# Recommender tower on one core: four table buffers instead of three, with the loads asked for in another order

**Profiler page.** The page is one execution under the profiler, slowest core; times in us unless marked ns, Lnnn a source line. Parts: engine busy times, 40 slices in busy tenths (PEclk is TensorE's granted clock), DMA queues, the critical chain, the costliest instruction groups (busy, mean ns, idle before and its releaser), DMA issues.

```text
span 123.4 us, 3514 instructions
## 1 busy us (share of the span) xinstructions
PE 95.1 (77%) x1472; PEld 78.1 (63%) x1472; DVE 65.8 (53%) x178; ACT 62.1 (50%) x145; POOL 77.1 (62%) x80
## 2 busy tenths in 40 slices
PE   4922999594879989296988097999679948678793
PEld 4922768382758657073876076999579928677691
DVE  0065448755798884769059707942496140583212
ACT  0009172919799691949138807832484302572121
POOL 3877888878888888877878787877777750000000
PEclk9996579999999999999999965799999995899999
DMA  1899884858576799842112122221212210000000
GB/s 46 175 266 214 204 243 138 227 161 216 147 230 183 189 233 255 213 153 90 56 48 68 44 72 56 61 59 52 61 51 65 54 64 0 5 8 4 6 0 0
DMA packets 6147, 13.63 MB, mean 110 GB/s; under 512 B 2198, under 2 KB 2458, under 8 KB 6004
## 3 DMA queue, kind: packets, MB, share of 16 engines
q1 hardware_dynamic: 3828, 8.69, 26.1%
q0 software_dynamic: 2304, 4.72, 15.1%
HBM read 13.28 MB, written 0.00 MB: 108 GB/s over the span
## 4 chain that ended last, share of the span: by engine, by line
POOL 60%; issue 19%; PE 8%; DMA 5%; DVE 2%; SPq 2%; POOLq 1%
POOL rows L314 60%; PE hid L370 3%; PE gram L363 2%; DMA rows<-in_tbl_dram,idx 2%; SPq L290 2%; DMA pairs<-stage 2%; DMA idx<-in_ids_dram 1%; DVE pairs L193 1%; PE hid L388 1%; PE acc L370 1%; POOLq L95 1%; DVE stage L195 1%; PE tp L396 1%; PE tp L352 0%; DVE h L482 0%
## 5 line engine op out<-in xcount | busy, mean ns | idle before, releaser
L314 POOL DMA_INDIRECT rows<-in_tbl_dram,idx x72 | 76.2, 1058 | 22.7 <-issue 21.6
L334 PE MATMUL acc<-onehot,high 125*128 125x512 f32 x72 | 29.2, 434 | 12.9 <-issue 5.1
L497 DVE TENSOR_SCALAR onehot<-wanted,rownum 125x512 fp32r<-125x512 int32 x63 | 26.0, 482 | 8.2 <-DMA wanted<-in_ids_picked_dram 8.2
L334 PEld LDWEIGHTS acc<-onehot,high 125*128 125x128 f32 x72 | 13.8, 201 | 20.4 <-ACT onehot L577 6.8
L341 PE MATMUL acc<-onehot,low 125*128 125x512 f32 x72 | 26.3, 412 | 0.0
L193 DVE COPY pairs<-gram 27x64 f32<-27x64 f32 x64 | 13.8, 216 | 14.4 <-PE gram L363 13.5
L363 PE MATMUL gram<-embT 128*27 128x26 f32 x1024 | 15.0, 202 | 7.4 <-issue 3.8
L363 PEld LDWEIGHTS gram<-embT 128*27 128x27 f32 x1024 | 12.7, 115 | 10.1 <-issue 8.7
L193 ACT COPY pairs<-gram 27x64 f32<-27x64 f32 x64 | 13.1, 205 | 11.3 <-PE gram L363 10.3
L501 DVE TENSOR_TENSOR low<-table,high 125x1024 fp32r<-125x1024 f32 x9 | 11.1, 1229 | 13.3 <-ACT high L564 13.3
L564 ACT CAST high<-table 125x1024 fp32r<-125x1024 f32 x9 | 9.4, 1048 | 14.7 <-issue 11.5
(11 more groups left out here) (35 smaller groups left out, 61.1 us busy)
## 6 DMA issues: line engine op xcount, KB each, us to landing
table<-in_tbl_dram SPq DMA_DIRECT2D x9, 448.0 KB
wanted<-in_ids_picked_dram SPq DMA_DIRECT2D x9, 250.0 KB
rows<-in_tbl_dram,idx POOLq DMA_INDIRECT x72, 4.8
w_sb<-in_w_dram SPq DMA_DIRECT2D x1, 1024.0 KB, 14.1
w_sb<-in_w_dram SPq DMA_DIRECT2D x1, 512.0 KB, 8.7
table<-in_tbl_dram SPq DMA_DIRECT2D x9, 52.0 KB
pairs<-in_dense_dram SPq DMA_DIRECT2D x4, 8.0 KB
pairs<-stage SPq DMA_DIRECT2D x4, 4.5 KB
```

Source lines behind the costliest of these rows:

```text
L314: pool.indirect_dma_start(rows[:, c % ROWBUFS, t, :], None, gathered[t], bass.IndirectOffsetOnAxis(ap=idx[:, c, t:t + 1].bitcast(U32), axi ...
L334: nc.tensor.matmul(acc[i % 2][:, :], high[:, i % 2, k, :], onehot[:, i % 2, k, :], start=(n == 0), stop=False)
L497: nc.vector.tensor_scalar(onehot[:, i % 2, k, :], wanted[:, i % TABLEBUFS, :], rownum[:, k:k + 1], None, ALU.is_equal).then_inc(s_onehot, 1)
```

**Old kernel.**

| What | Value |
| --- | --- |
| median of 3 executions | 124.6 us (123.99 to 124.68) |
| the profiled execution, its span | 125.28 us, 123.4 us |
| GpSimd: 72 gathers | 76.2 us busy, mean 1,058 ns |
| GpSimd idle between gathers | 21.6 us, 71 times, 0.30 us each |
| VectorE: 63 comparisons (onehot) | 26.0 us busy; 8.2 us idle ahead of them for index rows |
| VectorE: 9 subtractions (low) | 11.1 us busy, mean 1,229 ns; one of them started at 34.25 us |
| TensorE: longest wait in the picks | 4.5 us, for a table's high part |
| TensorE's granted clock, 70 to 80 us | 0.66 |
| chain that ended last | gathers 60% of the span |
| loads asked for by SyncE | index row and table of the first pick at 1.22 and 1.62 us, of the ninth at 42.08 and 42.38 us; first-layer weights at 43.19 us |

**Task.**

```python
e = jnp.stack([tbl_0[ids[:, 0]], tbl_1[ids[:, 1]], ..., tbl_26[ids[:, 26]]], axis=1)   # 512 x 27 x 128
z = jnp.einsum('bnd,bmd->bnm', e, e)[:, i, j]          # i, j = triu_indices(27, k=1): 351 pairs
h = jnp.concatenate([z, dense_ctx], axis=1)            # 512 x 367
h = jnp.maximum(h @ W_top1 + b_top1, 0.0)              # 367 x 512
h = jnp.maximum(h @ W_top2 + b_top2, 0.0)              # 512 x 256
y = h @ W_top3                                         # 256 x 1
```

**Modification.** A fourth buffer is added for the tables and one for the index rows. For each pick the table is asked for first and its index row second. The index rows are loaded to 128 partitions, of which the comparisons still read 125. All nine tables are asked for before the second- and third-layer weights and the biases. The computation is the same.

```diff
-TABLEBUFS = 3
+TABLEBUFS = 4
...
-        wanted = sb("wanted", [PR, TABLEBUFS, B], I32)
+        wanted = sb("wanted", [P, TABLEBUFS, B], I32)
...
-            def load_picked(i):
+            def load_wanted(i):
                 if i >= TABLEBUFS:
                     sp.wait_ge(s_onehot, (i - TABLEBUFS + 1) * LASTK)
                     sp.wait_ge(s_lasthot, i - TABLEBUFS + 1)
                 sp.dma_start(wanted[:, i % TABLEBUFS, :],
-                             ids_picked[i:i + 1, :].to_broadcast([PR, B])).then_inc(s_wanted[i % TABLEBUFS], 16)
+                             ids_picked[i:i + 1, :].to_broadcast([P, B])).then_inc(s_wanted[i % TABLEBUFS], 16)
+
+            def load_table(i):
                 if i >= TABLEBUFS:
                     sp.wait_ge(s_low, i - TABLEBUFS + 1)
...
-            for i in range(TABLEBUFS):
-                load_picked(i)
+            for i in range(K):
+                load_table(i)
+                load_wanted(i)
             sp.dma_start(w2_sb[:, :, :], w2).then_inc(s_small, 16)
             sp.dma_start(w3_sb[:, :], w3).then_inc(s_small, 16)
             sp.dma_start(b1_sb[:, :], b1).then_inc(s_small, 16)
             sp.dma_start(b2_sb[:, :], b2).then_inc(s_small, 16)
-            for i in range(TABLEBUFS, K):
-                load_picked(i)
             sp.dma_start(w1_sb[:, :, :], w1).then_inc(s_w1, 16)
```

More of the change, by code:

```diff
@@ L496, in _ @@
                 for k in range(LASTK):
-                    nc.vector.tensor_scalar(onehot[:, i % 2, k, :], wanted[:, i % TABLEBUFS, :], rownum[:, k:k + 1],
+                    nc.vector.tensor_scalar(onehot[:, i % 2, k, :], wanted[0:PR, i % TABLEBUFS, :], rownum[:, k:k + 1],
                                             None, ALU.is_equal).then_inc(s_onehot, 1)
@@ L573, in last_onehot @@
                     act.wait_ge(s_pick, i - 1)
-                nc.scalar.activation(off[:, :], wanted[:, i % TABLEBUFS, :], ACT.Abs,
+                nc.scalar.activation(off[:, :], wanted[0:PR, i % TABLEBUFS, :], ACT.Abs,
                                      bias=last_negated[:, :]).then_inc(s_off, 1)
```

**Predicted.** GpSimd's chain of 72 gathers was taken to set the end: path gain 0, collisions plus or minus 1 us, the tail about 1 us either way, leaning to less. Predicted 124.2 us, 8 times in 10 between 122.3 and 125.9.

**After the run.** The kernel now needs 1.6% more time.

The changed kernel took 126.39 us (median of 4 executions, 125.66 to 126.59) and the kernel before 124.64 us (123.99 to 125.92): a ratio of 1.0163, 95% interval 1.0085 to 1.0241. It is slower, and lies above the predicted range. Ratios here leave out executions over 1.5% above the fastest of the same kernel, so they can differ a little from the ratio of the medians.

The account below looks back on a forecast made before the run.

Parts of the forecast that it names:

- the term for collisions between gathers and VectorE: In the sum for the gather chain: collisions between gathers and VectorE fall otherwise, worth plus or minus 1 us.
- A second step: In the stage of the nine tables: the change takes away VectorE's 8.2 us of waiting for index rows.
- the picks were to end 3 to 5 us sooner: At the end of the picks: less waiting on VectorE and TensorE ends them some 3 to 5 us sooner.
- GpSimd's chain of gathers sets the end: Over the whole kernel: GpSimd's 72 gathers, one behind the other, set the end, the last landing at 102.17 us.
- earlier picks bring nothing: On the path to the end: path gain 0, since TensorE then waits longer for the same gathers.
- the gathers' excess in the stage of the picks: In the stage of the nine tables: it costs the gather chain some 6 to 7 us, taken to be VectorE's doing.
- the second-layer weights come in time: Behind the picks: the weights, asked for near 40 us, are wanted only near 60 us, so arrive in time.
- The forecast way to slower: Near the last gathers: earlier picks move TensorE's reduced clock there, 3.3 us against 1.9 us slack, about 126 us; slower 0.24.
- The stretch from the last gather's start to the end: Behind the last gather: its 22 us stay, but for the reduced clock's place in them, about 1 us either way.

**Why the prediction was wrong.**

**The main cause of the measured time**, 126.39 us for 124.64. The gathers on GpSimd set the end, and they came later: VectorE's subtraction of 1.22 us, which makes the low part of each table, held gathers up for 7.8 us in all, against 4.2 us in the kernel before; its comparisons held them up for 2.4 us against 3.7. Together that is 2.3 us more, in one profiled execution of each. The last gather started 2.24 us later (101.91 for 99.67 us). With the subtraction cut to an eighth from the third table on, the changed kernel fell from 126.39 to 121.89 us, a ratio of 0.9839 to the kernel before on the same chip, and its gathers from 78.5 to 73.3 us. The same cut took the gathers of the kernel before from 76.2 to 72.4 us, so most of the difference between the two kernels' gathers went with it.

**The step that failed** was the term for collisions between gathers and VectorE: it was set at plus or minus 1 us, because VectorE's 63 comparisons and 9 subtractions stay as they are. It measured plus 2.3 us. The durations do stay. What changed is when they run. Before, VectorE waited 13.3 us in all for ScalarE's high part ahead of its nine subtractions; now it waits 0.7 us there, and most tables follow one another with no gap, though it waits twice for TensorE, 6.2 us in all. A gather held back by a comparison gets through, and in the changed kernel the next one often comes up right behind the start of a subtraction: at 33.36 us it took 2.02 us beside a subtraction that had begun at 33.25, and the same 2.02 us at 21.05 and 46.87 us. In the kernel before, a gather that started 0.05 us ahead of a subtraction, at 50.25 us, took 0.95 us. So what a subtraction costs depends on where in it a gather starts, and the sum had taken this for about even.

A second step was mis-sized but did not bear on the time. The 8.2 us of waiting for index rows were to go; 6.5 us of them was the wait for the very first row, and 6.1 us of it stayed. What went was the 13.3 us of waiting for the high parts, which the forecast had not named. So VectorE's last comparison started at 49.5 and not 58.4 us, 9 us sooner where the picks were to end 3 to 5 us sooner.

The Trainium skill's page "SBUF — State Buffer", section "Who interferes with whom", says that a VectorE instruction with two inputs in SBUF contends with a GpSimd instruction that reads SBUF, and that this contention is an exclusive lock. This case's trace agrees in that: the gather of 34.32 us in the kernel before, which reads its indices from SBUF, took 2.07 us beside a subtraction of two SBUF inputs from 34.25 to 35.48 us.

**Which part of the change does it.** The index rows to 128 partitions. The changed kernel with 125 partitions put back took 124.17 us, ratio 1.0 (0.9916 to 1.0084) to the kernel before, and VectorE waited 19.3 us for index rows, a gap at each of the nine tables, though none right ahead of the subtraction; gathers lost 4.6 us behind subtractions there. The kernel before with 128 partitions alone took 125.56 us against 124.31, ratio 1.0212 (1.0121 to 1.0304), and there VectorE's waits for index rows and for high parts fell from 8.2 and 13.3 us to 5.1 and 2.5 us. The fourth buffer, the order of the loads and the later weights show no effect of their own beyond that interval.

No run here shows the engines of one load; that the index rows come sooner is what VectorE's waits for them show, 19.3 us with 125 partitions in the changed kernel and 6.1 us with 128.

**What the prediction had right.** That GpSimd's chain of gathers sets the end and that earlier picks bring nothing: they came 9 us sooner, and TensorE's wait for gathered rows from 50 us on went from 2.1 to 10.0 us. This holds only while the gathers are long: with the short subtraction in the kernel before, the last gather started at 96.6 us and no gather was left in the chain that ended last. That the gathers' excess in the stage of the picks is VectorE's doing: with six loads added and VectorE's comparisons over, eleven gathers in a row from 46.81 us took 0.94 or 0.95 us each at a mean DMA share of 0.73, as in quiet. That the second-layer weights come in time: they were asked for at 28.66 us, where about 40 was forecast, and nothing waited for them.

**The forecast way to slower** was TensorE's reduced clock near the last gathers, at 126 us. The time came near it, by another way. The clock from 80 to 100 us was lower in the changed kernel (granted 0.83 and 0.85 where it had been 1.00, which is 2.4 GHz; so part of it ran at 1.2 GHz, after a stretch from 70 to 80 us with TensorE busy for 4.67 us), but TensorE still waited 3.2 us for rows there, at 97 us, and so had room. From the landing of the last gather to the end the granted clock was 0.92 in both kernels. And over eleven profiled executions the mean clock does not follow the time: 0.873 with 123.78 us, 0.918 with 126.4 us. The stretch from the last gather's start to the end was 24.7 and 25.4 us in two executions of the changed kernel, for 25.6 and 26.3 in two of the kernel before, so it gave up to 1 us back; the forecast had it as about 1 us either way.

**What stays open.** The collisions differ between executions of one kernel: with 128 partitions alone, 4.3, 6.7 and 6.4 us behind subtractions at 123.78, 125.37 and 126.4 us. Why an execution falls into one pattern or another was not tried. That the missing gaps cause it, and not a shifted rhythm of the whole, is read from the timelines and from the 125 partitions; a kernel that puts a gap back by a wait on VectorE was not run. The length of the gaps alone does not give the loss: the changed kernel with six loads added had less idle time than the changed kernel (VectorE waited 1.8 us for TensorE and 0.9 us for high parts, for 6.2 and 0.5) and lost 5.8 us behind subtractions, not 7.8. Why the stretch behind the last gather is shorter was not settled either.

**What to carry to other kernels.**

When one engine's chain sets the end, ask what other engines do to that chain as they get faster: here index rows that came sooner took most of VectorE's gaps ahead of its subtractions away, more of the gathers' time was lost behind those, and the kernel took 1.6% longer. An operation that holds another engine up is priced by where it is met, so look for the operations ahead of it and behind it in the timeline, and not only at its length. With such collisions one trace is one draw: compare several executions before reading a difference of 1%.

**What the runs showed of the hardware that was not expected.**

- A gather (indirect DMA on GpSimd) costs 0.947 us plus 0.30 us to the next, to within some hundredths, at DMA shares of 0.2 as of 1.0; beside VectorE's work from SBUF it took up to 2.41 us. Beside VectorE's copies out of PSUM, behind the picks, gathers kept their 0.95 us.
- Comparisons of 0.48 us hold gathers up as well, in steps of some 0.33 and 0.24 us (1.28 and 1.19 us for a gather), 2.2 to 3.7 us in all in every one of eleven profiled executions.
- Executions of the kernel before spread from 122.4 to 126.94 us on one chip, more than the change moved the median.
